# A three-block vision network on one core: attention scores by pairs of images, and a new order of work in its attention and expert stages

### What does this kernel compute?

```python
x = x + attention(_ln_c(x))           # 8 images, 64 channels, 16 x 16 pixels
t = tokens(x); t = t + gated_ffn(_ln_t(t)); x = images(t)
x = x + involution(_ln_c(x))
t = tokens(x); t = t + moe(_ln_t(t)); x = images(t)

# attention, for each image b with N = 256 pixels and 64 channels
q = Wq x + bq; k = Wk x + bk; v = Wv x + bv
attn = softmax(q^T k * 64 ** -0.5, axis=-1)          # 256 x 256
out = attn v + Wp x + bp

# moe, for each token (8 experts of width 64, two used)
probs = softmax(tokens @ router_w.T)
rw, re = top_k(probs, 2); rw = rw / rw.sum(-1)
for e in range(8):
    h = gelu(tokens @ w1[e] + b1[e], approximate=False)
    out = out + combine[:, e:e + 1] * (h @ w2[e] + b2[e])
```

### What was edited?

In the attention stage the query is kept whole, both halves in one tile of 128 rows, written by one ScalarE instruction for each chunk in place of two on 64 rows; the zero rows and their two memsets are gone. `scores` takes two images at once, one of each half: their products run over 64 rows each, on the lower and on the upper rows, and alternate, into two of now four score banks. ScalarE takes the exponentials two images ahead where it took them one ahead; the square of the expert weights (`w1_norm`), the product that sums it (`weights_norm`) and `weight_scales` move from the middle of the stage to its end; VectorE and TensorE have their orders written out anew.

In the last stage `router(0)` stands right behind `involve(3)`. VectorE searches the experts of the first chunk first, with the four small operations of the norm's root set between the steps, takes the gates by an exponential and a reciprocal in place of a tanh, and then applies the norm. The wide copy of the inverse deviation is made by ScalarE from `token_rstd`, for both chunks. VectorE copies the first chunk's transposed gates out. `spread` uses one pair of banks for the steps 0 to 6, `moe1` two pairs in turn; the order of TensorE is new, and three fewer `keep_clock` products are issued ahead of the first `moe1`. The diff, cut:

```diff
@@ -128,7 +128,7 @@
-        q_sb = a_sb[:, 0:NHALF * NJ, :].rearrange("p (h j) n -> p h (j n)", h=NHALF)
+        q_sb = a_sb[:, 0:NJ, :].rearrange("p j n -> p (j n)")
         k_sb = sb("k_sb", [128, COLS])
...
@@ -278,19 +279,19 @@
         THIRD = {4: [0, 1], 5: [2, 3], 6: [4, 5], 7: [6, 7]}
-        NORM_IMAGE = 1
+        NORM_IMAGE = 5
         LN2_STEPS = [6, 7]
-        MOE_CB, MOE_Y = [(0, 7), (3, 4)], [5, 6]
-        MOE_Z = [(1, 2), (3, 4)] * 2 + [(1, 2)] * 4
+        MOE_CB, MOE_Y = [(0, 7)] * 7 + [(1, 2)], [5, 6]
+        MOE_Z = [(1, 2), (3, 4)] * 4
         IMGS = [(i, h) for i in range(IH) for h in range(NHALF)]
-        S_BANK, T_BANK, X_BANK, NORM_BANK = [1, 2, 0], [6, 7], [3, 5], 4
+        S_BANK, T_BANK, X_BANK, NORM_BANK = [1, 2, 0, 4], [6, 7], [3, 5], 2
         CONV_BANK, MEAN_BANK, VAR_BANK, ROW_BANK = 7, 6, 2, [1, 2, 6, 7]
...
         INV_BANK = [0, 1, 2, 3]
-        TANH_UNITS, GATES_OUT_UNITS = [-1, 9], [5, 13]
+        WIDE_UNIT, TANH_UNIT, GATES_OUT_UNIT = 1, 5, 9
         ROUTER_BANK, CT_BANK = [4, 0], [7, 6]
...
@@ -462,25 +460,25 @@
                 act.wait_ge(pool_done, POOL_BQ)
-                for h in range(NHALF):
-                    act.activation(chunk(q_sb[half(h), h], t), ps[half(h), 6 if t == 0 else 3, :], ACT.Identity,
-                                   bias=bq_scaled[half(h), :], scale=SCALE).then_inc(q_ready, 1)
+                act.activation(chunk(q_sb, t), ps[:, 6 if t == 0 else 3, :], ACT.Identity,
+                               bias=bq_scaled[:, :], scale=SCALE).then_inc(q_ready, 1)
                 act.wait_ge(v_done, t + 1)
...
             exp_scores(0)
+            exp_scores(1)
             q_and_v(1)
             for n in range(B):
-                if n + 1 < B:
-                    exp_scores(n + 1)
-                if n == NORM_IMAGE:
+                if n + 2 < B:
+                    exp_scores(n + 2)
+                if n == NORM_IMAGE + 1:
...
                                    accum_out=w1_norm[:, 0:1]).then_inc(norm_ready, 1)
-                if n == B - 1:
+                if n == B - 2:
                     ln_square(1, 0)
...
@@ -585,10 +583,22 @@
                                ACT.Copy).then_inc(a_ready_act, 1)
-            for t in range(NT):
-                ln_square(3, t)
-                ln_copy_out(3, t)
-                ln_inverse_root(3, t)
+            first_half = slice(0, NTOK // NT)
+            def ln_widen(t):
+                act.wait_ge(root_ready, t + 1)
+                act.activation(rstd_wide[:, t], token_rstd[:, 2 * JC * t:2 * JC * (t + 1)].unsqueeze(2)
+                               .to_broadcast([128, 2 * JC, C]), ACT.Copy).then_inc(ln_rstd, 1)
+            ln_square(3, 0)
+            ln_copy_out(3, 0)
+            ln_inverse_root(3, 0)
+            ln_square(3, 1)
+            ln_copy_out(3, 1)
+            act.wait_ge(top_ready, 1)
+            act.activation(top[:, 3, first_half], top[:, 2, first_half], ACT.Exp, scale=-1.0).then_inc(weight_exp, 1)
+            ln_widen(0)
+            ln_inverse_root(3, 1)
             act.preload_act_table_set("gelu_and_others")
...
@@ -613,10 +622,12 @@
                 gelu(u)
-                if u in GATES_OUT_UNITS:
-                    gates_out(GATES_OUT_UNITS.index(u))
-                if u == TANH_UNITS[1]:
+                if u == WIDE_UNIT:
+                    ln_widen(1)
+                if u == TANH_UNIT:
                     tanh_of_tops(1)
+                if u == GATES_OUT_UNIT:
+                    gates_out(1)
...
@@ -735,8 +746,22 @@
             row_max(1)
+            row_max(2)
+            normalise(0)
             k_evict(1)
-            normalise(0)
+            row_max(3)
+            normalise(1)
+            row_max(4)
+            normalise(2)
+            row_max(5)
+            normalise(3)
+            row_max(6)
+            normalise(4)
+            row_max(7)
+            normalise(5)
+            x1_sum(0)
+            normalise(6)
+            normalise(7)
...
@@ -771,13 +796,7 @@
                                              ALU.mult, ALU.subtract).then_inc(tok_ready, 1)
-            for n in range(2, B):
-                row_max(n)
-                normalise(n - 1)
-                if n == NORM_IMAGE + 3:
-                    weight_scales()
-            x1_sum(0)
-            normalise(B - 1)
+            weight_scales()
             weight_parts()
...
@@ -929,55 +948,112 @@
...
+            def scaled_difference(t):
+                dve.wait_ge(root_ready, t + 1)
                 dve.tensor_tensor(top_of(2, t), top_of(2, t), tok2(token_rstd, t), ALU.mult).then_inc(top_ready, 1)
...
+            def variance_eps(t):
+                dve.wait_ge(ln_log, 2 * 3 + t + 1)
+                signal(dve.tensor_scalar(var[:, t], ln_bank(3, t, 1)[:, 0:2 * JC], EPS[LN_EPS_COLUMN[3]], None,
+                                         ALU.add))
+            def newton_product(t):
+                dve.wait_ge(ln_root, 2 * 3 + t + 1)
+                signal(dve.tensor_tensor(g[t], var[:, t], root[:, t], ALU.mult))
+            def newton_rest(t):
+                signal(dve.scalar_tensor_tensor(r[t], g[t], -0.5, root[:, t], ALU.mult, ALU.mult))
+            def finished_root(t):
+                dve.scalar_tensor_tensor(tok2(token_rstd, t), r[t], 1.5, root[:, t],
+                                         ALU.add, ALU.mult).then_inc(root_ready, 1)
+            def search_and_gates():
+                dve.wait_ge(router_done, 1)
+                step(best(0))
+                step(equal_best(0))
+                step(best_keys(0))
+                step(best_key(0))
+                step(best_mask(0))
+                step(others(0))
+                variance_eps(0)
+                step(second_best(0))
+                newton_product(0)
+                step(best_difference(0))
+                newton_rest(0)
+                step(second_equal(0))
+                finished_root(0)
+                step(second_keys(0))
+                scaled_difference(0)
+                step(second_key(0))
+                step(second_mask(0))
+                dve.wait_ge(weight_exp, 1)
+                step(dve.tensor_scalar(top_of(5, 0), top_of(3, 0), 1.0, None, ALU.add))
+                step(dve.reciprocal(top_of(4, 0), top_of(5, 0)))
+                signal(dve.tensor_tensor(tok(comb, 0), tok(mask1, 0), every(4, 0), ALU.mult))
+                step(dve.tensor_tensor(top_of(5, 0), top_of(3, 0), top_of(4, 0), ALU.mult))
+                step(dve.tensor_tensor(tok(comb2, 0), tok(mask2, 0), every(5, 0), ALU.mult))
+                step(dve.tensor_tensor(tok(lg2, 0), tok(comb, 0), tok(comb2, 0), ALU.add))
+                ln_apply(3, 0)
                 dve.wait_ge(pool_done, POOL_TROWS)
+                by_tile = lambda tile: tok(tile, 0).rearrange("p (j h) e -> p j h e", h=NHALF)
+                place = lambda n: comb_parts[:, 0:JC, :].rearrange(
                     "p j (h x) -> p j h x", h=NHALF)[:, :, :, NE * n:NE * (n + 1)]
                 step(dve.tensor_copy(place(0), by_tile(lg2)))
+                variance_eps(1)
                 step(dve.tensor_tensor(by_tile(comb), by_tile(lg2), place(0), ALU.subtract))
+                newton_product(1)
                 step(dve.tensor_copy(place(1), by_tile(comb)))
+                newton_rest(1)
                 dve.tensor_tensor(place(2), by_tile(comb), place(1), ALU.subtract).then_inc(comb_ready, 1)
+                dve.wait_ge(dve_step, steps)
+                finished_root(1)
+            def gates_out(t):
+                dve.wait_ge(ct_done, t + 1)
+                dve.tensor_copy(chunk(comb_t16, t), ps[:, CT_BANK[t], :]).then_inc(ct_ready[t], 1)
...
@@ -996,32 +1072,28 @@
-            def ln_token_root(t):
-                signal(dve.scalar_tensor_tensor(tok2(token_rstd, t), newton_r[:, 2 * JC * t:2 * JC * (t + 1)], 1.5,
-                                                root[:, t], ALU.add, ALU.mult))
             for i in range(IH):
...
             dve.wait_ge(in_moe, 16)
-            ln_refine(3, 0)
-            ln_widen(3, 0)
-            ln_token_root(0)
-            first_keys(0)
-            first_expert(0)
-            ln_apply(3, 0)
-            second_expert(0)
-            ln_refine(3, 1)
-            ln_widen(3, 1)
-            ln_token_root(1)
-            gates(0)
-            gate_thirds(0)
+            search_and_gates()
+            dve.wait_ge(logits_ready, 1)
+            step(best(1))
+            step(equal_best(1))
+            gates_out(0)
+            step(best_keys(1))
+            step(best_key(1))
+            weighted(0)
             ln_apply(3, 1)
-            first_keys(1)
-            weighted(0)
-            first_expert(1)
             weighted(1)
-            second_expert(1, experts_ready)
+            step(best_mask(1))
+            step(others(1))
+            step(second_best(1))
+            signal(best_difference(1))
+            step(second_equal(1))
+            scaled_difference(1)
```

(176 more changed lines are left out.)

2 lines of the change are left out of this document (removed).

### What does the profiler show before the change?

The page is one execution under the profiler, slowest core; times in us unless marked ns, Lnnn a source line. Parts: engine busy times, 40 slices in busy tenths (PEclk is TensorE's granted clock), DMA queues, the critical chain, the costliest instruction groups (busy, mean ns, idle before and its releaser), DMA issues.

```text
span 137.2 us, 2744 instructions
## 1 busy us (share of the span) xinstructions
PE 125.5 (91%) x1023; PEld 67.3 (49%) x1028; DVE 85.0 (62%) x236; ACT 79.1 (58%) x165; POOL 30.1 (22%) x54
## 2 busy tenths in 40 slices
PE   6999899999999899799999997989999997997991
PEld 2364767675637143232224386858767852222220
DVE  1374468767663378586684633577676795981872
ACT  3162379867556899996765172837514389435300
POOL 6499892000000000000399000000000000166000
PEclk9999999999999999999999999999999999999999
DMA  3990000000000000000000000000000000000102
GB/s 122 432 373 0 0 0 2 5 0 2 0 0 5 0 0 0 0 0 0 5 0 0 0 0 0 7 0 5 2 5 5 0 0 5 0 0 0 42 35 76
DMA packets 1452, 3.87 MB, mean 28 GB/s; under 512 B 160, under 2 KB 544, under 8 KB 1440
## 3 DMA queue, kind: packets, MB, share of 16 engines
q1 hardware_dynamic: 1008, 3.15, 5.8%
q10 hardware_dynamic: 432, 0.56, 1.1%
HBM read 3.18 MB, written 0.52 MB: 27 GB/s over the span
## 4 chain that ended last, share of the span: by engine, by line
PE 69%; ACT 12%; DVE 11%; issue 6%; DVEq 0%; ACTq 0%
PE ps L1062 7%; PE ps L1040 6%; PE ps L1105 5%; PE ps L1200 5%; PE ps L1424 5%; PE ps L1397 4%; PE ps L1215 4%; PE ps L1045 4%; PE ps L1186 3%; ACT a_sb L597 3%; PE ps L1053 3%; PE ps L1347 3%; ACT probs_t L512 3%; PE ps L1133 2%; PE ps L1283 2%
## 5 line engine op out<-in xcount | busy, mean ns | idle before, releaser
L372 POOL CAST table<-table 128x196 bf16<-128x196 f32 (+3 forms) x16 | 8.3, 575 | 45.6 <-DVE xn L825 45.6
L597 ACT ACTIVATE a_sb<-ps,moe_sb 128x512 f32<-128x512 f32 x16 | 10.0, 687 | 8.3 <-PE ps L1397 8.2
L1062 PE MATMUL ps<-idle 128*128 128x512 bf16 x44 | 13.4, 418 | 1.5 <-DVE idle L629 1.2
L418 ACT ACTIVATE sq<-ps 128x512 f32<-128x512 f32 x8 | 4.8, 597 | 15.5 <-PE ps L1040 15.5
L989 DVE TENSOR_TENSOR windows<-a_sb,ps 128x512 f32<-128x512 f32 x16 | 10.3, 683 | 5.3 <-issue 3.7
L818 DVE TENSOR_TENSOR windows<-h,gate_b 128x512 f32<-128x512 f32 x16 | 10.7, 735 | 4.5 <-ACT h L521 2.5
L512 ACT ACTIVATE probs_t<-ps,bn_shift,bn_scale_in 128x512 f32<-128x512 f32 x16 | 11.6, 775 | 3.1 <-PE ps L1186 3.0
L521 ACT ACTIVATE h<-ps,bn_shift,bn_scale 128x512 f32<-128x512 f32 x16 | 11.5, 770 | 2.5 <-PE ps L1200 2.4
L392 POOL TENSOR_SCALAR top<-top 128x8 f32<-128x8 f32 x1 | 0.2, 197 | 44.2 <-ACT top L602 44.2
L1424 PE MATMUL ps<-windows,moe_sb 128*64 128x512 f32 x32 | 9.6, 617 | 0.1
L1045 PEld LDWEIGHTS ps<-early_sb,sq 128*128 128x128 f32 x64 | 7.9, 191 | 3.5 <-ACT sq L418 2.3
(11 more groups left out here) (228 smaller groups left out, 242.3 us busy)
## 6 DMA issues: line engine op xcount, KB each, us to landing
ffn_sb<-in_ffn SPq DMA_DIRECT2D x1, 968.0 KB, 6.1
moe_sb<-in_moe SPq DMA_DIRECT2D x1, 718.0 KB, 8.2
x_sb<-in_x SPq DMA_DIRECT2D x2, 256.0 KB, 3.5
conv_sb<-in_conv SPq DMA_DIRECT2D x1, 490.0 KB, 6.9
early_sb<-in_early ACTq DMA_DIRECT2D x1, 288.0 KB, 4.2
out<-centred SPq DMA_DIRECT2D x1, 256.0 KB, 2.0
early_sb<-in_early ACTq DMA_DIRECT2D x1, 129.0 KB, 3.3
out<-centred ACTq DMA_DIRECT2D x1, 128.0 KB, 1.8
```

The costliest lines, as they stand in the source:

```text
L597: act.activation(hg[:, u, :], ps[:, MOE_Z[u // NHALF][h], :], ACT.Gelu, bias=M("b1")[:, p:p + 1]).then_inc(hg_ready, 1)
L1062: pe.matmul(ps[:, bank, :], idle[:, 0:128], idle[:, :], start=True, stop=True)
```

### How fast was the old version?

| | |
|---|---|
| median of 3 timed executions | 140.25 us |
| the three | 139.11, 140.25, 140.26 us |
| profiled execution, its own time | 139.48 us |
| its span in the profile | 137.2 us |
| PE busy | 125.5 us (91%) |
| DVE busy | 85.0 us (62%) |
| ACT busy | 79.1 us (58%) |
| POOL busy | 30.1 us (22%) |
| chain that ended last, by engine | PE 69%, ACT 12%, DVE 11%, issue 6% |

### Did it help?

New time over old: 0.9695, so faster.

The changed kernel took 136.59 us (median of four executions, 134.85 to 140.28) beside 139.88 us of the kernel before; the ratio is 0.9695, with a 95% interval of 0.9616 to 0.9774. Medians here are of all executions, while ratios and intervals leave out those more than 1.5% above the fastest of their kernel (here 140.28 and 137.31 us), so a ratio need not be that of the two medians. The first profile caught a long fall: 140.28 us, mean clock 0.949. A second profile of the same kernel, 135.91 us with a mean clock of 0.987, has a short one; the stages are read from the second.

What follows compares the result with a forecast made beforehand. The chain was taken to run mainly through TensorE, with VectorE and ScalarE setting attention's pace after the change. 140.25 - 2.0 (attention) - 1.0 (last stage) = 137.2 us, range 135.2 to 139.6.

Steps and rivals of the forecast that it cites:

- Attention gives 2.0 us: Attention stage: 64-row score tiles and one query pass let the next norm's second centring start about 2.0 us earlier.
- some 3.5 us for the scores: Attention stage: paired 64-row scores save TensorE about 0.9 us for each pair, some 3.5 us in all.
- The weight scales behind the last division cost about 1 us: End of attention: weight scales, hidden in the middle before, now follow the last division and give back about 1 us.
- The first expert product starts about where it did: Last stage: gates end about 2 us earlier but the norm is applied later; first expert product at 110.3 to 110.5.
- Earlier gates of both chunks close 1.0 us of TensorE's holes: Last stage, from the first expert product: earlier gates close about 1.0 us of some 2.5 us of TensorE holes.
- The clock as the strongest way to the other side: Start of either stage or the next: thinner TensorE work halves the clock, costing 4 to 5 us; slower by over 1%: 0.10.

### Why was the prediction right, and which term was too small?

The forecast was 137.2 us from 140.25; the changed kernel took 136.59 us in its first timing, with the kernel before at 139.88, and 135.86 us (139.69 before) in a later one. The main cause is the two halves of the change, each on its own, adding up. The attention half alone took 137.48 us and the last-stage half alone 137.97 us, both beside 139.49 us: 2.0 and 1.5 us. That 136.59 us lies so near the forecast is in part luck. The forecast summed 3.0 us of gain; the profiles show 2.0 + 1.9 = 3.9 us at full clock, and two of the four executions of that first timing (140.28 and 137.31 us, mean clocks 0.949 and 0.987) had falls of the clock, which the sum did not hold.

*Attention gives 2.0 us: right, in size and in mechanism.* The step was that scores as two 64-row tiles halve TensorE's time for them (0.9 us a pair), that the last division so comes near 32 us in place of 34.9, that the later weight scales give some of it back, and that 2.0 us are left. Four images' scores took 2.00 us in 64-row tiles and 3.69 us over 128 rows under the same orders, which is 0.85 us a pair. The last division started 15.73 us after the first scores where it had started 18.60 us after them, 2.87 us earlier. The stage, from the first scores to the second centring of the next norm, went from 23.83 to 21.83 us. That the scores with the single query pass carry it, and not the new orders alone, is shown by the run that kept the orders and put the 128-row scores and the two-pass query back: its stage took 24.63 us, 0.80 us longer than in the kernel before, and the kernel took 138.69 us. Of some 3.2 us that TensorE saves on the scores (3.69 + 1.89 + 1.89 against 2.00 + 1.13 + 1.13 us) the stage shows 2.8 us with the same orders. The forecast had some 3.5 us for the scores. It called the 1.13 us of four 64-row instructions of 512 columns half of the serial time; against the 1.97 us that as many columns took over 128 rows it is 0.57 of it, and the difference is 0.84 us, which is what was measured. What the scores and the single query pass are worth apart was not tried.

The Trainium skill says in "TensorEngine Tiling (Array Packing)", under PSUM Bottleneck, that tiling speeds up TensorE but not the evacuation of PSUM, and that the copy out of PSUM may become the bottleneck after a fourfold speedup. The trace agrees with the first part: the row maximum, which reads the scores from PSUM, took 0.69 us an image before and after. TensorE's idle time in the stage grew from 0.35 to 1.0 us, but its longest wait there, 0.64 us, was for a division by the row sums, so these rows do not show PSUM as the limit.

*The weight scales behind the last division cost about 1 us: right.* They stand at 32.43 to 33.56 us on the chain of waits of the changed kernel's first profile, between the last division and the wide copy of the deviation, six small VectorE instructions in 1.1 us. From the start of the last division to VectorE's first instruction of the norm's root it was 3.12 us before (34.25 to 37.37) and 4.10 us after (31.06 to 35.16): 1.0 us more.

*The first expert product starts about where it did, counted from the start of its stage: right.* At full clock, in the kernel with two zero products put back, it starts 9.27 us after the first centring of the last norm, where it started 8.95 us after it.

*Earlier gates of both chunks close 1.0 us of TensorE's holes: the direction was right, the term was less than half its size.* From the first expert product to the end it was 26.92 us and became 24.69 us: 2.23 us. Less the 0.32 us of the later start, the last stage gives 1.91 us at full clock. The first chunk's gates are ready 2.3 us earlier (109.30 - 99.24 = 10.06 us after the first centring, against 12.36 us), and the second chunk's transpose comes 3.1 us earlier (20.28 against 23.41 us). The forecast had counted some 2.5 us of holes, those inside groups among them, and some 21.6 us of work, and let fewer than half of the holes close. Nearly all did: from the first expert product to the end of the last TensorE product it was 23.95 us (110.28 to 134.23) and became 21.70 us (108.51 to 130.21), next to those 21.6 us of work. TensorE's visible waits shrank from 1.3 us, 1.1 of them for the copies of the transposed gates, to 0.3 us, and 1.0 us more, inside groups counted as busy, went as well (22.44 to 21.43 us). That the earlier gates did all of this is argued: banks and order changed with them.

*The clock as the strongest way to the other side: it did happen, and in the median it was outweighed.* The forecast priced a fall of the granted clock for a few microseconds at 4 to 5 us; a fall of that length cost about 1 us, and one of 14 us cost 5. In one execution it stayed at half for some 14 us of the last stage, and from the first centring of the last norm to the end it took 39.3 us (138.2 - 98.87) where the kernel with two zero products put back took 33.96 us: 5.4 us more. In the other profiled execution it lasted some 3.5 us; then the first expert product came 10.22 us after the centring in place of 9.27, 0.95 us late. In the two profiled ones the clock fell 0.3 and 0.7 us into a pair of 512-column instructions that followed eight instructions of 16 columns and eight of 2 columns; a group of 64-column instructions stood ahead of those, and the only wait listed between was one of 0.24 us. With two zero products of 512 columns between the two narrow groups the mean clock was below 0.99 in none of 10 executions, without them in 7 of 11. In a profile with 128-row scores the same narrow stretch passed at full clock, and the clock fell near 111.5 us, behind the second router group, so the stretch is not the only place. The Trainium skill calls the clock gate two-valued, 1.2 or 2.4 GHz ("TensorE: Matmul & The Clock Gate", Part 1); the trace agrees, with 0.50 or 1.00 in every stretch that holds no change of it.

What stays open: why the same narrow stretch kept its clock in all four executions with the attention of before, how two executions of the changed kernel came to 137.6 us at the mean clock of others with 135.9, and which part of the last stage's rebuilding (search before norm, exponential gates, banks, order) gave how much of its 1.9 us; that was not tried apart.

### What carries over to other kernels?

Where a product contracts over 64 rows and the other 64 are zeros, two such products as 64-row tiles into two PSUM banks can cost TensorE little more than half the time, also in float32 (2.00 us against 3.69 for four images' scores); but new orders around it can lose time by themselves, so the two should be priced apart. In a stage that TensorE fills, look inside groups that count as busy for holes too: busy time fell by 1.0 us at the same work. When zero products are cut or moved, look at the granted clock over several executions, since a fall that comes in half of them can be missed in one; with two zero products between two groups of narrow products none was seen in 10 executions, and the medians, 135.30 with them and 135.86 us without, are too close to call.

### What did the hardware show that was not expected?

In a profile of the changed kernel TensorE was counted busy for 2.00 of the 2 us from 102 to 104 us, and yet the granted clock fell there (mean 0.87). The work ahead of the fall was eight instructions of 16 columns and eight of 2 columns. The same kernel held half rate for 3.5 us in one execution and for 14 us in another.
